# Two of the last six residual sums split between ScalarE and GpSimd in an adaLN retention block on 8 cores

## What was changed

For chunks 12 and 14 the sum isn't made by VectorE. ScalarE copies the product from PSUM into float32 space in SBUF (`osum`, in `tabq`, whose tables are no longer read by then), and GpSimd adds that and the residual, both in SBUF. `ffn_out(14)` waits for ScalarE's copy of chunk 12 in place of VectorE's sum, and SyncE's stores of chunks 12 and 14 wait for GpSimd. The stores keep their order in the queue, and VectorE keeps the sums of chunks 10, 11, 13 and 15.

```diff
+    def osum(t):
+        return tabq[:].bitcast(F32)[:, 1024 * (t // 2 % 2):1024 * (t // 2 % 2 + 1)]
...
         @blk.vector
...
             relu_last(14)
             relu_last(15)
-            for t in range(10, NCH):
+            for t in (10, 11, 13, 15):
                 out_add(t)
...
         @blk.scalar
...
             ffn_g1(15)
+            for i, t in enumerate((12, 14)):
+                sc.wait_ge(S["t_o"], t + 1)
+                sc.copy(osum(t), ps_o(t)).then_inc(S["a_oc"], 1)
...
         @blk.gpsimd
...
+            for i, t in enumerate((12, 14)):
+                g.wait_ge(S["a_oc"], i + 1)
+                g.wait_ge(S["d_seq"], vm[("x2", t)])
+                g.tensor_tensor(xr(t), osum(t), xr(t), ALU.add).then_inc(S["p_out"], 1)
...
         @blk.sync
...
                 if t >= 7:
-                    s.wait_ge(S["d_seq"], vm[("out", t - 7)])
+                    if t - 7 in (12, 14):
+                        s.wait_ge(S["p_out"], (t - 7 - 10) // 2)
+                    else:
+                        s.wait_ge(S["d_seq"], vm[("out", t - 7)])
                     s.dma_start(out_d[128 * (t - 7):128 * (t - 6), :], xr(t - 7)).then_inc(
                         S[f"s_o{(t - 7) % 12}"], 16)
...
         @blk.tensor
...
                 elif tt == 9:
                     t.wait_ge(S["d_seq"], vm[("x2", 14)])
+                elif tt == 14:
+                    t.wait_ge(S["a_oc"], 1)
                 elif tt >= 10:
                     t.wait_ge(S["d_seq"], vm[("out", tt - 2)])
```

More of the change, by code:

```diff
@@ L256, in build_nc @@
         + [f"s_o{i}" for i in range(12)]
-        + ["d_seq",
+        + ["d_seq", "a_oc", "p_out",
            "t_mod", "t_hT", "t_kT", "t_blk", "t_S", "t_Y", "t_P", "t_sbw", "t_gn",
```

## What the kernel has to compute

```python
mod = (_silu(L0_c) @ L0_wmod).reshape(L0_c.shape[0], 6, 1, -1)
sa, ca, ga, sb, cb, gb = (mod[:, 0], mod[:, 1], mod[:, 2], mod[:, 3], mod[:, 4], mod[:, 5])
...
h = _layernorm(x, axis=-1) * (1 + ca) + sa
x = x + ga * _L0_attn_ref(h, ...)          # retention with decay, group norm, W_o
h = _layernorm(x, axis=-1) * (1 + cb) + sb
x = x + gb * _L0_ffn_ref(h, ...)           # the last line: residual plus product

def _L0_ffn_ref(x, Win, bin_, W1, b1, W2, b2, Wout, bout):
    s = jnp.einsum('btd,dm->btm', x, Win) + bin_
    h = jax.nn.relu(s[..., None] * W1 + b1)
    g = jnp.einsum('btmh,mh->btm', h, W2) + b2
    out = jnp.einsum('btm,md->btd', g, Wout) + bout
    return out
```

## Where the time went without the edit

| what | value |
|---|---|
| median of 3 runs | 377.38 us (375.05 to 379.49) |
| the profiled execution's own time | 375.39 us |
| its span (slowest of 8 cores) | 373.8 us; the cores 369.8 to 373.8 us |
| PE busy | 321.7 us (86%) |
| VectorE busy | 253.4 us (68%) |
| ScalarE busy | 165.1 us (44%) |
| GpSimd busy | 67.5 us (18%) |
| VectorE's sums of chunks 10 to 15 start at | 362.68, 363.82, 364.95, 366.30, 367.44, 368.78 us |
| last work of ScalarE | 363.62 to 363.98 us |

### One profiled run, no edit

The page is one execution under the profiler, slowest core; times in us unless marked ns, Lnnn a source line. Parts: engine busy times, 40 slices in busy tenths (PEclk is TensorE's granted clock), DMA queues, the critical chain, the costliest instruction groups (busy, mean ns, idle before and its releaser), DMA issues.

```text
span 373.8 us, 7944 instructions; the slowest of 8 cores (369.8 to 373.8 us)
## 1 busy us (share of the span) xinstructions
PE 321.7 (86%) x2818; PEld 167.7 (45%) x2818; DVE 253.4 (68%) x544; ACT 165.1 (44%) x256; POOL 67.5 (18%) x116
## 2 busy tenths in 40 slices
PE   0068899799997999999989999999879889999853
PEld 0053445265543555565534455545434445555430
DVE  0485666225684988746687643798779977888795
ACT  1242457761241465753102354234341487777760
POOL 8000049240002014000020000420229700000000
PEclk9999999999998999999999999999999999999995
DMA  7999969999996666900039500893050423599728
GB/s 158 223 172 245 239 174 154 153 164 164 262 161 109 110 115 94 133 4 2 1 58 165 230 2 2 112 208 136 2 225 2 84 56 58 169 268 245 220 115 337
DMA packets 36054, 51.67 MB, mean 138 GB/s; under 512 B 20079, under 2 KB 20335, under 8 KB 35888
## 3 DMA queue, kind: packets, MB, share of 16 engines
q0 software_dynamic: 14416, 27.66, 42.9%
q1 hardware_dynamic: 21024, 22.05, 19.8%
q10 hardware_dynamic: 576, 1.45, 1.6%
HBM read 60.20 MB, written 8.39 MB: 183 GB/s over the span
## 4 chain that ended last, share of the span: by engine, by line
PE 58%; DMA 18%; DVE 11%; issue 6%; ACT 3%; POOL 2%; DVEq 0%; ACTq 0%; POOLq 0%
PE ps_a L910 22%; PE ps_a L899 11%; DMA ybf<-wm 9%; DMA wq_sb<-wq 9%; PE ps_b L1054 6%; PE ps_a L1054 4%; PE ps_b L929 2%; PE psY L968 2%; PE psY L977 2%; POOL ybf L736 2%; PE psKV L1068 2%; DVE qf L538 1%; PE psM L874 1%; PE psM L1080 1%; PE psM L845 1%
## 5 line engine op out<-in xcount | busy, mean ns | idle before, releaser
L899 PE MATMUL ps_a<-hT,wq_sb 128*128 128x512 bf16 x256 | 61.2, 391 | 6.6 <-DVE hT L327 4.0
L910 PE MATMUL ps_a<-wv_sb,hT 128*128 128x512 bf16 x256 | 61.5, 383 | 0.0
L910 PE MATMUL ps_a<-wk_sb,hT 128*128 128x512 bf16 x256 | 58.7, 379 | 1.4 <-DVE kt L408 1.4
L419 DVE TENSOR_TENSOR st<-ps_b,kb_sb 128x512 bf16<-128x512 f32 x64 | 41.2, 684 | 26.2 <-PE ps_b L929 26.1
L736 POOL DMA_DIRECT2D ybf<-wm x40 | 21.8, 566 | 111.6 <-PE psM L845 43.5
L632 ACT CAST vt<-ps_a 128x512 bf16<-128x512 f32 x32 | 18.8, 586 | 52.5 <-PE ps_a L910 52.5
L899 PEld LDWEIGHTS ps_a<-hT,wq_sb 128*128 128x128 bf16 x256 | 24.8, 100 | 37.5 <-issue 14.1
L910 PEld LDWEIGHTS ps_a<-wk_sb,hT 128*128 128x128 bf16 x256 | 24.1, 97 | 28.2 <-issue 1.9
L607 ACT COPY kfm<-psM 128x1024 bf16<-128x1024 bf16 x16 | 16.2, 1013 | 43.5 <-PE psM L874 43.5
L910 PEld LDWEIGHTS ps_a<-wv_sb,hT 128*128 128x128 bf16 x256 | 22.8, 99 | 26.9 <-issue 1.4
L408 DVE TENSOR_TENSOR kt<-ps_a,kf_sb 128x512 bf16<-128x512 f32 x32 | 22.0, 687 | 15.5 <-PE ps_a L910 15.1
(11 more groups left out here) (154 smaller groups left out, 453.5 us busy)
## 6 DMA issues: line engine op xcount, KB each, us to landing
ybf<-wm POOLq DMA_DIRECT2D x40, 256.0 KB, 10.6
xa<-x SPq DMA_DIRECT2D x18, 512.0 KB, 8.3
out<-xa SPq DMA_DIRECT2D x8, 512.0 KB, 3.2
wq_sb<-wq POOLq DMA_DIRECT2D x8, 256.0 KB, 31.2
wk_sb<-wk POOLq DMA_DIRECT2D x8, 256.0 KB, 19.9
wv_sb<-wv POOLq DMA_DIRECT2D x8, 256.0 KB, 28.2
wq_sb<-wo POOLq DMA_DIRECT2D x1, 2048.0 KB, 17.5
xa<-x POOLq DMA_DIRECT2D x4, 512.0 KB, 19.4
```

The lines of the kernel that those rows point to most:

```text
L419: done(v.tensor_mul(st[c % 2][:, 1024 * gg + 512 * rnd:1024 * gg + 512 * (rnd + 1)], ps_b[:, 512 * gg:512 * (gg + 1)], mask), ("S", c, rnd))
L899: mm = t.matmul(ps, wq[:, 1024 * h + 128 * dc:1024 * h + 128 * (dc + 1)], hT[c % 3][:, 512 * dc:512 * (dc + 1)], start=(dc == 0), stop=(dc ...
L910: mm = t.matmul(ps, hT[c // 4 % 3][:, 512 * dc + 128 * i:512 * dc + 128 * (i + 1)], w[:, 4096 * h + 512 * dc:4096 * h + 512 * (dc + 1)], s ...
```

## Forecast, written ahead of the run

The prediction took store traffic on the DMA engines, full from about 364.74 to 372.5 us, to bound the last stretch; 377.4 us plus a 1.8 us hole in the ordered stores gave 379.2 us, range 376.9 to 381.3.

## On the chip

Run time went up by 1.2%.

The changed kernel takes 381.7 us (median of 4 runs, 380.63 to 382.63), the kernel before 378.03 us over the same rounds. The ratio is 1.0121, interval 1.0081 to 1.0161. The same two kernels were timed once more beside one of the experiments, which gave 1.0085 (1.0043 to 1.0127). The change makes the kernel about 1% slower.

The account below looks back on a forecast made before the run.

Parts of the forecast that it names:

- VectorE gains nothing: Last stretch: sums of chunks 13 and 15 wait for products chained to earlier sums, so the last sum still ends near 370.0 us.
- The copy takes 1.1 us and GpSimd's sum 2.4 us: Chunk 12: ScalarE's copy done at 365.9 us, GpSimd's sum (1.6 to 3.2 us possible) at 368.3 in place of 366.16.
- a hole of 1.8 us: Stores: DMA engines run dry at 367.36 us, chunk 12 starts moving at 369.1, and chunk 13 queues behind it.
- The span ends when the last store has landed: End of the program: nothing is made up after the store hole, so 377.4 + 1.8 gives 379.2 us.
- The strongest way to be slower: GpSimd's sums and VectorE's sums 13 and 15 contend on SBUF: up to 3.5 us, about 382; slower by over 1%: 0.17.
- With 1.2 us for GpSimd's sum the hole closes: Last stretch: should GpSimd take near 1.2 us per sum, nothing changes, 377.4 us; within 1% had 0.80.

## Afterwards

### Why the prediction was too low

The forecast was 379.2 us, range 376.9 to 381.3, and 381.7 was measured. Times said to be "behind the start of the sum of chunk 10" are medians over the 8 cores of a profile.

The main cause is GpSimd's closing drain. At the end of the program each engine waits until its own pipeline is empty, and GpSimd's wait ends 7.3 us after its last operation. Before the change GpSimd's last work was over at 297 us of 373.8, so this wait was hidden behind the work of the others. With the sum of chunk 14 on GpSimd its last operation ends 7.9 us behind the start of the sum of chunk 10, the drain at 15.2 us and the program at 15.4 us, where it ended at 11.55 us before. That is 3.9 us, 1.0%. What shows it: one GpSimd add of 0.20 us, put behind the last sum of the kernel before, moves the end by 3.4 us, to 14.95; the same add 4.8 us earlier moves it by 0.2, within the spread of the cores, and timed in the same rounds these two kernels are about 3 us apart (379.02 and 375.82 us); and with chunk 14 given back to VectorE the end came sooner by 2.30 us, just as much as GpSimd's last operation did.

Point by point:

- *VectorE gains nothing, since each of its sums waits for a product that waits for its own sum before.* Right. Its last sum ends 6.91 us behind the start of the sum of chunk 10, 7.11 before, and the time freed shows as waits of 1.06 and 1.27 us ahead of its sums.
- *The copy takes 1.1 us and GpSimd's sum 2.4 us.* Right: 1.01 and 2.34 us. The Trainium skill (GPSIMD Engine Reference, the measured two-input add) has about 2.6 cycles per element at 1.2 GHz, from which an estimate was 2.2 us; the trace is 5% above it.
- *The stores queue behind GpSimd's sum, a hole of 1.8 us.* Right in size: the DMA engines stand still for 1.8 us, and the last store is seen 1.7 us later (13.04 and 11.35 us). Holding these stores with no work on GpSimd, and releasing them 0.2 to 0.3 us sooner than the change does, cost 1.2 us.
- *The span ends when the last store has landed, with nothing else behind the sums.* Wrong, and this is the step that failed: the sum (377.4 us before, plus the hole of 1.8) had no term for what an engine does behind its last operation. The last store was no longer the last thing: 2.2 us lie between it and the end of GpSimd's drain (13.04 and 15.21 us). Adding those to the forecast of 379.2 us gives 381.4, beside the 381.7 measured (with 378.03 us for the kernel before in the same rounds in place of 377.4, 3.9 more is 381.9).
- *The strongest way to be slower is that GpSimd's and VectorE's sums hold each other up on SBUF.* Not seen: VectorE's sums next to GpSimd's took 1.23 us, 1.22 before, and the last of them was no later. The 382 us that was put to this way lies near the measured time by luck, and its 3.5 us of delay was worked out from no row.
- *With 1.2 us for GpSimd's sum the hole closes.* It wasn't put to a test, as the sum took 2.34 us, but by the prediction's own terms it doesn't: with the copy done at 365.9 us, a sum of 1.2 us and 0.84 us until the transfer starts, chunk 12 moves at 367.94, 0.6 us after the DMA engines run dry at 367.36. That case was 378.0 us and not 377.4.
- With the drain this late, the hole isn't even on the path any more. With the stores of 13 and 15 issued ahead of those of 12 and 14 the last one was seen at 11.85 us, and the end stayed at 15.44. The two costs don't add; the later of the two sets the end.

The drain was there to be read in the trace before: GpSimd's last scaling of `ybf` ended at 297.18 us and the drain at 304.4. The prediction looked at the engine's operations and not at what follows the last of them.

The Trainium skill (VectorE: DVE Perf Modes, The DRAIN you can't avoid) has about 12 ns, on all five engines, for the drains of the runtime's code ahead of and behind a kernel. The drains here carry lines of the kernel's program, and whether they are the same ones isn't shown. At the end SyncE's is about as short (7 to 13 ns), and ScalarE's and VectorE's last no longer than the operation still running; GpSimd's ends 7.3 us behind its last operation in each of the eight profiles, so for this one the measurement decides and not the 12 ns.

The first ratio, 1.0121, is larger than 3.9 us of 377. The repeat gave 1.0085 and both intervals hold 1.010. In the profiles the rest lies in how late the last stage starts on the slowest core, and on the chip of the repeat that was also late with GpSimd's work as before and only the stores held (366.75 us). With the change and the stores in another order, on another chip than the repeat's, it was no later than before (362.3 and 362.68 us). So no part of the rest is claimed for the change; where it comes from stays open.

### What to carry to other kernels

Look at what each engine does after its last operation, and keep GpSimd's last operation well ahead of the end: here, as worked out from the traces, it had to be some 7.6 us before the end of the program to be free (7.3 us of drain and 0.2 to 0.3 us in which the engines meet). A small add that ended 9.1 us before the end was free. Before moving work to an idle engine in the last microseconds, see whether the engine that gives it up is the limit; here VectorE's last sum ended only 0.2 us sooner with two sums fewer, since its sums waited for products in a chain of their own. In a queue that issues in order, a slow producer holds up those behind it that are ready: issuing the ready stores first brought the last one in 1.2 us sooner.

### What was not expected of the hardware

- GpSimd's drain ends 7.22 to 7.33 us behind its last operation on all 8 cores of all 8 profiles, whatever that was: an add of 128x8 (0.20 us), one of 128x1024 (2.34 us) or a scaling of 128x512 (0.80 us). Not every drain of GpSimd is that long: the one at the start of the program, where GpSimd has done nothing but four small memsets, took 0.18 to 0.19 us in all these profiles (lines of the changed kernel, core 2, below). What in the work between makes the closing one long isn't shown by any run; whether it would be shorter in a program whose GpSimd issues no DMAs wasn't tried.

```profile
L97 POOLq DRAIN  x1: 184/184/184, 0.6 to 0.6; - x1
L97 POOL MEMSET const-uint8-127<- x1: 117/117/117, 0.6 to 0.6; 128x1 uint8 x1
```

- GpSimd's float32 add of two SBUF operands (2.34 us for 128x1024) and VectorE's adds of one PSUM and one SBUF operand (1.22 us) ran side by side with VectorE's as fast as before (1.23 us). GpSimd's add was never measured alone, so whether it was slowed is not shown.
